# Gated cross-attention block: the last two pairs of heads of each batch kept in SBUF, loads of the stored heads issued elsewhere

**Trace summary.** The page is one execution under the profiler, slowest core; times in us unless marked ns, Lnnn a source line. Parts: engine busy times, 40 slices in busy tenths (PEclk is TensorE's granted clock), DMA queues, the critical chain, the costliest instruction groups (busy, mean ns, idle before and its releaser), DMA issues.

```text
span 390.0 us, 6227 instructions; the slowest of 8 cores (384.7 to 390.0 us)
## 1 busy us (share of the span) xinstructions
PE 371.7 (95%) x1974; PEld 317.1 (81%) x1974; DVE 276.9 (71%) x683; ACT 234.5 (60%) x559; POOL 157.6 (40%) x218
## 2 busy tenths in 40 slices
PE   5799999999999999999999999899968999999996
PEld 4577887999989998888888988678856887888885
DVE  4586867877797777465479876758738993869724
ACT  4444467888888886545488877975635442652520
POOL 1342234265545653403244465493716635142000
PEclk9899999999999999999999999999998999999999
DMA  7954533445664465312346548544395201001102
GB/s 174 322 148 108 137 87 79 116 113 153 168 179 123 113 177 163 87 49 55 82 103 167 143 105 265 166 123 121 84 246 125 86 2 27 0 2 54 55 0 108
DMA packets 31007, 44.97 MB, mean 115 GB/s; under 512 B 4224, under 2 KB 12160, under 8 KB 30976
## 3 DMA queue, kind: packets, MB, share of 16 engines
q1 hardware_dynamic: 30976, 44.58, 42.0%
HBM read 21.76 MB, written 6.03 MB: 71 GB/s over the span
## 4 chain that ended last, share of the span: by engine, by line
PE 69%; DVE 10%; DMA 7%; ACT 5%; issue 4%; POOL 2%; SPq 1%; DVEq 0%; ACTq 0%; POOLq 0%
PE job L555 17%; PE job L569 8%; PE score L649 7%; PE out L624 7%; PE out L649 7%; PE tr L601 7%; PE job L641 5%; PE score L587 4%; PE score L590 4%; DMA heads_raw<-heads 2%; DMA first_stage<-wv 2%; PE out L569 2%; DMA heads<-out_sb 2%; DVE mixed L1010 2%; ACT probs L782 1%
## 5 line engine op out<-in xcount | busy, mean ns | idle before, releaser
L1138 POOL TENSOR_SCALAR probs<-probs,inv_sums 128x256 f32<-128x256 f32 (+1 forms) x128 | 67.4, 539 | 122.1 <-DVE inv_sums L948 122.1
L782 ACT ACTIVATE probs<-probs,neg_max 128x256 f32<-128x256 f32 (+1 forms) x128 | 70.8, 558 | 19.4 <-DVE neg_max L941 19.1
L954 DVE TENSOR_TENSOR pT<-tr,pT 128x512 fp32r<-128x512 f32 (+1 forms) x96 | 53.0, 594 | 11.8 <-ACT pT L794 10.4
L941 DVE CUSTOM_DVE_ANT_0 probs<-score,band 128x256 f32<-128x256 f32 (+1 forms) x128 | 57.0, 481 | 2.8 <-PE score L590 1.8
L555 PE MATMUL job<-ctxT,wqk 128*128 128x512 f32 x192 | 53.3, 414 | 2.1 <-ACT ctxT L768 1.1
L794 ACT ACTIVATE pT<-tr 128x512 fp32r<-128x512 f32 (+1 forms) x96 | 45.2, 520 | 16.1 <-PE tr L601 16.0
L555 PE MATMUL job<-xT,wqk 128*128 128x512 f32 x180 | 47.2, 399 | 0.0
L601 PE MATMUL tr<-ident,probs 128*128 128x128 f32 x320 | 43.7, 274 | 2.4 <-DVE pT L954 1.6
L624 PE MATMUL out<-pT,v 128*128 128x256 f32 (+3 forms) x256 | 42.4, 308 | 0.8 <-issue 0.8
L555 PEld LDWEIGHTS job<-ctxT,wqk 128*128 128x128 f32 x192 | 34.4, 193 | 9.6 <-ACT ctxT L768 1.8
L601 PEld LDWEIGHTS tr<-ident,probs 128*128 128x128 f32 x320 | 36.7, 140 | 6.2 <-DVE pT L954 2.8
(11 more groups left out here) (130 smaller groups left out, 623.8 us busy)
## 6 DMA issues: line engine op xcount, KB each, us to landing
k_twice<-k_hi SPq DMA_DIRECT2D x64, 128.0 KB, 3.0
q_stack<-q_parts SPq DMA_DIRECT2D x64, 128.0 KB, 2.3
heads<-out_sb SPq DMA_DIRECT2D x15, 256.0 KB, 3.5
ring<-wk SPq DMA_DIRECT2D x9, 256.0 KB, 3.3
ring<-wq SPq DMA_DIRECT2D x9, 256.0 KB, 2.9
x<-x SPq DMA_DIRECT2D x8, 256.0 KB, 7.5
ring<-wo SPq DMA_DIRECT2D x8, 256.0 KB, 2.9
heads_raw<-heads SPq DMA_DIRECT2D x4, 512.0 KB, 5.6
```

Of the source, the lines that this page charges most:

```text
L782: act.activation(probs[:, h, score_span(i)], probs[:, h, score_span(i)], ACT.Exp, bias=neg_max[:, c:c + 1], scale=-1.0, accum_out=sums[:, ...
L941: nc.vector.tensor_tensor_reduce(out=probs[:, h, score_span(i)], in0=score_ps[h][:, 0:n], in1=band[:, at_key:at_key + n], scale=-(HEAD ** ...
L954: dve.tensor_tensor(pT[:, h, LO, first:first + n, :], tr_ps[h][:, 0:n * P].rearrange("p (n m) -> p n m", m=P), pT[:, h, HI, first:first + ...
L1138: pool.tensor_scalar(probs[:, h, score_span(i)], probs[:, h, score_span(i)], inv_sums[:, c:c + 1], 1.0, ALU.mult, ALU.mult).then_inc(norme ...
```

**Old kernel.**

| what | value |
|---|---|
| time, median of 3 runs | 393.39 us (392.04 to 393.64) |
| time of the profiled execution | 392.01 us |
| its span, slowest core (core 3) | 390.0 us |
| spans of the 8 cores | 384.7 to 390.0 us |
| PE busy | 371.7 us, 95% |
| DVE / ACT / POOL busy | 71% / 60% / 40% |
| DMA traffic | 44.97 MB, mean 115 GB/s |
| PE busy from 286 to 294 us | 4.37 of 8.00 us |
| PE busy from 236 to 250 us | 12.34 of 14.00 us |

**Reference program.**

```python
# x, ctx: (16, 512, 512) f32; 16 heads of 64; keys within 128 of the query
q, k, v = (layernorm(x) @ Wq), (ctx @ Wk), (ctx @ Wv)
scores = where(|i - j| > 128, -inf, q @ k.T / sqrt(64))      # per head
heads = softmax(scores) @ v                                  # (512, 16 * 64) per sequence
x = x + tanh(g_xattn) * (heads @ Wo)
y = layernorm(x); y_prev = shift_down_by_one(y)
r = sigmoid((mu_r * y + (1 - mu_r) * y_prev) @ W_r.T)
kk = (mu_k * y + (1 - mu_k) * y_prev) @ W_k.T
out = x + tanh(g_ffn) * r * (relu(kk) ** 2 @ W_v.T)
```

**Patch.** The outputs of each batch's last two pairs are written to buffers of their own (`first_kept`, `second_kept`) and never stored; the other six pairs of each batch go through DRAM as before. `first_kept` lies in the part of `x1` that `load_x_again` fills later, so this load now also waits for the last split of the first batch's heads. The first two loads of the first batch's heads stand ahead of `double_k(14)` instead of behind it, with a wait for the end of step 11; the first two of the second batch stand ahead of `load_x_again` instead of behind it. The split of a tile is now two instructions on ACT and two on DVE or POOL (six pairs, two pairs), and the projection sums its pairs in the order in which the steps computed them. The arena grows from 216 to 220 KB.

```diff
+KEPT = 2
+ORDER = [[p for p, of in STEPS if of == b] for b in range(BATCHES)]
+SPILLED = [s for s, (p, b) in enumerate(STEPS) if ORDER[b].index(p) < PAIRS - KEPT]
+LAST_OF = [max(s for s, (_, of) in enumerate(STEPS) if of == b) for b in range(BATCHES)]
...
-        heads_raw = at("heads_raw", 112 * KB, [P, 2, PAIRS, P])
+        heads_raw = at("heads_raw", 112 * KB, [P, 2, PAIRS - KEPT, P])
+        heads_kept = [at("first_kept", X1 + 8 * KB, [P, KEPT, N]), at("second_kept", 215 * KB + 512, [P, KEPT, N])]
...
+        def heads_of(s):
+            pair, b = STEPS[s]
+            if s in SPILLED:
+                return out_sb[:, SPILLED.index(s) % 2, :]
+            return heads_kept[b][:, ORDER[b].index(pair) - (PAIRS - KEPT), :]
...
             def load_x_again():
                 sp.wait_ge(scored, TILES * (LAST + 1))
+                sp.wait_ge(heads_lo, TILES)
...
             def load_heads(b, t):
                 n = TILES * b + t
                 if t == 0:
+                    before = SPILLED[:1 + max(m for m, s in enumerate(SPILLED) if STEPS[s][1] == b)]
                     for i in range(2):
-                        last_kept = max(s for s, (_, of) in enumerate(STEPS[:LAST]) if of == b)
-                        sp.wait_ge(stored[i], 16 * len([s for s in range(last_kept + 1) if s % 2 == i]))
+                        sp.wait_ge(stored[i], 16 * len(before[i::2]))
+                if n == 0:
+                    sp.wait_ge(pv_done, 2 * (LAST_OF_FIRST + 1))
                 if n >= 2:
                     sp.wait_ge(heads_lo, n - 1)
-                pairs = PAIRS if b == 0 else PAIRS - 1
-                sp.dma_start(heads_raw[:, t % 2, 0:pairs, :], heads[b, t, :, 0:pairs, :]).then_inc(heads_loaded[t % 2], 16)
+                sp.dma_start(heads_raw[:, t % 2, :, :], heads[b, t]).then_inc(heads_loaded[t % 2], 16)
...
-                if s < LAST:
-                    double_k(s + 1)
                 if s == LAST - 2:
                     load_heads(0, 0)
                     load_heads(0, 1)
+                if s < LAST:
+                    double_k(s + 1)
...
-                    store_heads(s - 1)
+                    if s - 1 in SPILLED:
+                        store_heads(s - 1)
                 else:
+                    load_heads(1, 0)
+                    load_heads(1, 1)
                     load_x_again()
-            load_heads(1, 0)
-            load_heads(1, 1)
...
-                for e in {None: range(PAIRS), 0: range(PAIRS // 2), 1: range(PAIRS // 2, PAIRS)}[half]:
+                for i in {None: range(PAIRS), 0: range(PAIRS // 2), 1: range(PAIRS // 2, PAIRS)}[half]:
+                    e = ORDER[b][i]
...
             def heads_hi_part(b, t):
...
-                near = b == BATCHES - 1
-                pairs = PAIRS - 1 if near else PAIRS
-                act.activation(heads_p[:, t % 2, HI, 0:pairs, :], heads_raw[:, t % 2, 0:pairs, :],
-                               ACT.Copy).then_inc(heads_hi, 1 if near else 2)
-                if near:
-                    act.wait_ge(pv_done, 2 * (LAST + 1))
-                    act.activation(heads_p[:, t % 2, HI, PAIRS - 1, :], out_sb[:, LAST % 2, t * P:(t + 1) * P],
-                                   ACT.Copy).then_inc(heads_hi, 1)
+                act.activation(heads_p[:, t % 2, HI, 0:PAIRS - KEPT, :], heads_raw[:, t % 2, :, :], ACT.Copy).then_inc(heads_hi, 1)
+                act.wait_ge(pv_done, 2 * (LAST_OF[b] + 1))
+                act.activation(heads_p[:, t % 2, HI, PAIRS - KEPT:, :], heads_kept[b][:, :, t * P:(t + 1) * P],
+                               ACT.Copy).then_inc(heads_hi, 1)
...
             def add_halves(s, h):
-                if h == 0 and s >= 2:
-                    dve.wait_ge(stored[s % 2], 16 * (s // 2))
+                if h == 0 and s in SPILLED and SPILLED.index(s) >= 2:
+                    dve.wait_ge(stored[SPILLED.index(s) % 2], 16 * (SPILLED.index(s) // 2))
```

More of the change, by code:

```diff
@@ L220, in program @@
 def program(nc, x, ctx_t, g_attn, g_mix, wq, wk, wv, wo, mix_w, mu_of, out):
-    heads = nc.dram_tensor("heads", (BATCHES, TILES, P, PAIRS, P), F32, kind="Internal").ap()
+    heads = nc.dram_tensor("heads", (BATCHES, TILES, P, PAIRS - KEPT, P), F32, kind="Internal").ap()
     with ExitStack() as es:
         KB = 1024
-        arena_bytes = 216 * KB
+        arena_bytes = 220 * KB
         arena = es.enter_context(nc.sbuf_tensor("arena", [P, arena_bytes // 4], F32))
@@ L302, in program @@
         relu = at("relu", 168 * KB + DT * (N + 2) * 4, [P, 2, N])
-        assert 172 * KB + DT * (N + 2) * 4 <= OUT_SB + N * 4 and LAST % 2 == 1
         gate = at("gate", X1 + 16 * KB, [P, TILES, D])
@@ L456, in store_heads @@
                 sp.wait_ge(pv_done, 2 * s + 2)
-                sp.dma_start(heads[b, :, :, pair, :].rearrange("t p n -> p t n"),
-                             out_sb[:, s % 2, :].rearrange("p (t n) -> p t n", n=P)).then_inc(stored[s % 2], 16)
+                sp.dma_start(heads[b, :, :, ORDER[b].index(pair), :].rearrange("t p n -> p t n"),
+                             heads_of(s).rearrange("p (t n) -> p t n", n=P)).then_inc(stored[SPILLED.index(s) % 2], 16)
             for c in range(9):
@@ L640, in project_out @@
                     for a, c in PRODUCTS:
-                        last = pe.matmul(proj_ps[t % 2][:, :], heads_p[:, t % 2, a, e, :], wo_p[e // 4][:, c, e % 4, :],
-                                         start=e == 0 and (a, c) == (HI, HI), stop=e == PAIRS - 1 and (a, c) == (LO, HI))
+                        last = pe.matmul(proj_ps[t % 2][:, :], heads_p[:, t % 2, a, i, :], wo_p[e // 4][:, c, e % 4, :],
+                                         start=i == 0 and (a, c) == (HI, HI), stop=i == PAIRS - 1 and (a, c) == (LO, HI))
                 if half != 0:
@@ L957, in add_halves @@
             def add_halves(s, h):
-                if h == 0 and s >= 2:
-                    dve.wait_ge(stored[s % 2], 16 * (s // 2))
+                if h == 0 and s in SPILLED and SPILLED.index(s) >= 2:
+                    dve.wait_ge(stored[SPILLED.index(s) % 2], 16 * (SPILLED.index(s) // 2))
                 dve.wait_ge(pv_half, 2 * s + h + 1)
                 dve.wait_ge(pv_full, 2 * s + h + 1)
-                dve.tensor_tensor(out_sb[h * HEAD:(h + 1) * HEAD, s % 2, :], out_ps[h][0:HEAD, :], low_half[h * HEAD:(h + 1) * HEAD, :],
+                dve.tensor_tensor(heads_of(s)[h * HEAD:(h + 1) * HEAD, :], out_ps[h][0:HEAD, :], low_half[h * HEAD:(h + 1) * HEAD, :],
                                   ALU.add).then_inc(pv_done, 1)
@@ L967, in heads_lo_part @@
                 hi, lo = (heads_p[:, t % 2, a, :, :] for a in (HI, LO))
[L968 to L974, removed]
+                far = PAIRS - KEPT
+                dve.tensor_tensor(lo[:, 0:far, :], heads_raw[:, t % 2, :, :], hi[:, 0:far, :].bitcast(F32), ALU.subtract)
+                dve.tensor_tensor(lo[:, far:, :], heads_kept[b][:, :, t * P:(t + 1) * P], hi[:, far:, :].bitcast(F32),
+                                  ALU.subtract).then_inc(heads_lo, 1)
             def residual(b, t):
@@ L1126, in heads_lo_part @@
                 hi, lo = (heads_p[:, t % 2, a, :, :] for a in (HI, LO))
-                pool.tensor_tensor(out=lo, in0=heads_raw[:, t % 2, :, :], in1=hi.bitcast(F32), op=ALU.subtract).then_inc(heads_lo, 1)
+                far = PAIRS - KEPT
+                pool.tensor_tensor(out=lo[:, 0:far, :], in0=heads_raw[:, t % 2, :, :], in1=hi[:, 0:far, :].bitcast(F32), op=ALU.subtract)
+                pool.tensor_tensor(out=lo[:, far:, :], in0=heads_kept[b][:, :, t * P:(t + 1) * P], in1=hi[:, far:, :].bitcast(F32),
+                                   op=ALU.subtract).then_inc(heads_lo, 1)
             def ln_rstd(b, t, step, ready):
```

**Forecast.** The prediction took PE, busy for 95% of the span, as the bound, so only its gaps could be won. Its terms, 5.3 + 0.7 - 0.3 = 5.7 us, gave 387.7 us, with a range of 385.2 to 390.8 us.

**After the run.** Faster: a run takes 1.5% less time than it did.

The kernel after takes 387.34 us (median of 5 runs, 387.19 to 387.98) against 393.48 us of the kernel before on the same chip (392.04 to 393.74). The ratio is 0.985, with a 95% interval of 0.982 to 0.987. Timed again, beside the last experiment on another chip, it was 0.986 (0.983 to 0.988). One of the 17 runs of the kernel before on that chip was in the slow state (436.72 us) and is left out of every figure here.

A forecast was written before the change was run, and what follows sets the result against it.

The forecast's parts named there:

- The two gaps that it named: PE's gap behind the last attention step, 5.3 us, and ACT's 1.55 us wait ahead of the first batch's first split.
- The gap behind the last step: Behind the last attention step: store off the path, load landed by 286.8 us, so PE's whole gap goes.
- 5.3 us for it: Behind the last step: PE's idle time and slow matmuls go, 5.3 us, and transposes, mixing and feed-forward move along.
- 0.7 us in the first batch: Ahead of the first batch's first split: ACT waits 1.55 us, load about half a step earlier, 0.7 us reaches PE.
- 0.3 us lost to the added split instructions: Splits of the heads: extra instructions lie mostly behind PE's work, 0.3 us taken off the gain.
- the ways to end slower: SP's wait for step 11, or the projection meeting an unsplit weight chunk, stalls PE: about 396 us; chance of slower 0.04.
- The rival: In SP's queue, the wait for step 11 holds up the key copies and PE stalls: about 396 us; chance of slower 0.04.

The follow-up runs named there:

- the last experiment: The kernel before with only the places of the first two loads of each batch's heads moved, no pair more kept: 394.83 us, 1.001 of before.

**Why the prediction was right, and where it was not.**

The main cause of the 1.5% is that the projection no longer waits for its heads to come back from DRAM, at two places. The first is step 14, taken from its first score product to that of step 15, where the first batch's heads are split: 15.1 us before, 13.5 us after in the median core. The second is called the join here, the stretch from the first transposes behind the last attention step to the second batch's first output product: 3.6 us before, 0.8 us after.

Two parts of the change work together in this. With the pairs kept and all loads at their old places the kernel took 0.990 of before (390.45 against 394.34 us); with the loads moved and no pair more kept it took 1.001 of before (394.83 against 394.38 us); with both, 0.985 and 0.986 in two timings. So keeping the pairs brings two thirds of the gain by itself. The new places bring nothing by themselves, and 0.4 to 0.5% once the pairs are kept. They are not useless in the traces, though: by themselves they shorten the join to 0.9 us, more than the kept pairs do by themselves (2.2 us), but lengthen step 13, the one before, by 3.8 us, because SP stands at a wait for a store ahead of copies that PE needs.

The predicted time, 387.7 us, is 0.4 us from the measured 387.34 us. That it came so close is in part luck. The two gaps that it named did close, but the terms were off in size, one effect was missing, and the errors made up for each other.

- **The gap behind the last step closes wholly.** Forecast: the store off the path, the load issued when the store had gone out and landed 6.94 us later, ACT then ruled by the end of the last step. Held: ACT starts on the loaded heads without any wait on all eight cores, and the join falls from 2.4 to 4.7 us to 0.8 us on every core.
- **5.3 us for it, gap and slow matmuls, with all that follows moving along.** This is the step that failed. On core 3, the slowest, the idle time and slow matmuls did go, 3.9 and 1.6 us, but 2.6 us were given back before the first feed-forward product. The largest part is a new wait of PE between two transposes, 1.62 us, for the last tile of xn: DVE has it late because POOL computes its scale (rstd) behind a weight chunk, for which ACT waited 2.47 us behind the transfers of the heads and of x. On the other seven cores this wait is 0.76 to 0.77 us; before, four of them had none there and three had 0.33 to 0.76 us. And the slow matmuls were not a cost of every core: on four of the eight, PE's first twelve products took 3.0 to 3.1 us also in the kernel before, on core 5 after 2.77 us of idle time. Net of what is given back the term measured 2.9 us on core 3 (3.87 us at the join, 0.96 us lost behind it) and 3.1 us by the medians of the cores (3.62 to 0.79 us, and 18.57 to 18.32 us behind it).
- **0.7 us in the first batch.** Mis-sized the other way. Only one core's trace was read, which showed ACT waiting 1.55 us. The median core wins 1.6 us in step 14, core 6 wins 3.5 us. With only this pair of loads put back behind the key copies of step 14 (`double_k`), step 14 was 15.1 us again and ACT waited up to 2.75 us for the load. Nor do the loads go out half a step earlier: on core 3 it is 3.5 us, counted from the start of step 13, which takes 12.5 us.
- **0.3 us lost to the added split instructions.** Right in size and wrong in its reason. From the start of step 15 to the first transposes every core takes 0.3 to 0.4 us longer. The second half of the projection now takes pairs 6 and 7 first, whose weight chunks are split last, and on every core PE's weight loads wait 0.4 to 0.5 us for one of them. The prediction had this wait only among the ways to end slower. In core 6's list of waits of PE's weight loads, 255 to 266 us, this stands (the engine that waited, for what, total, times, longest):

```profile
PEld job L657 <- POOL wo_second_parts L1130: 0.4, 1, 0.4
```

- **From one core to the time.** Not in the sum at all. The terms as measured on core 3 are 3.87 us (join) and 1.42 us (step 14) won against 0.96 us behind the join, 0.35 us between the two stretches and some 0.5 us in the rest lost, 3.5 us in all. The rest of its 5.2 us was there before step 14, 1.7 us, and nearly all of that before its first score matmul (43.2 against 41.7 us), where the change does nothing. What the sum lacked is that the waits made the cores uneven, and the slowest one counts. In the second timing (medians over the runs of each kernel) the mean of the eight cores fell from 388.6 to 384.0 us and the slowest from 392.4 to 385.9 us, 4.6 against 6.5 us. In the profiled runs core 6 lost 3.5 us more than now in step 14 and 3.0 us more at the join, and went from 389.8 to 383.5 us.
- **The rival, that a new wait in SP's queue ahead of the key copies makes it slower.** In the kernel after it does not occur: step 13 is as long as before (12.5 us in the median core). It is real, though. With the moved loads in the kernel that stores every pair but the last, SP stood 5.1 us at the store's semaphore, PE idled 5.56 us, and step 13 grew by 3.8 us in the median core. The second kept pair matters in the time: with one pair kept and the loads at their new places, a store is ahead of the second batch's load again, and the kernel took 0.994 of before. Its join was 0.8 to 1.1 us on five cores and 2.5 to 4.7 us on three.

Open: how much of the time the earlier loads of the first batch bring, as the run without them differs by less than its interval; what the kernel before would take with the second batch's loads alone moved, which may be a good part of the gain, since the join fell to 0.9 us without a kept pair more; and why the transfers land later on some cores than on others. Whether the cores disturb one another was not tried.

**What to carry to other kernels.**

When an intermediate goes out to DRAM and comes back, look at which of its parts is written last and read first: that one pays store and load in series. Here 12 of 15 pairs still go out and come back; what paid was the waits, not the 1.6 of 45 MB that are no longer moved. Move a dependent load ahead of other transfers only when nothing it must wait for is still under way, because in a queue that waits in order it takes everything behind it along. And read such a wait on all cores, not on the slowest alone: the time is set by the worst sum of waits, and evening them out is a gain that no single core's trace shows.

**What the runs showed of the hardware.**

An idle time of the same length did not always cost clock. In the kernel before, behind the last step, the timelines of PE on core 5 and then on core 6:

```profile
293.70 3.00 PE L641 MATMUL job<-wo_first_parts,heads_parts 128*128 128x512 f32 x12 [2.77 <-DVE heads_parts L973]
```

```profile
294.07 4.51 PE L641 MATMUL job<-wo_first_parts,heads_parts 128*128 128x512 f32 x12 [2.75 <-DVE heads_parts L973]
```

Twelve equal matmuls, 3.00 us after 2.77 us of idle time and 4.51 us after 2.75 us. On core 7 they took 4.61 us after only 2.01 us. The granted clock from 294 to 302 us was 1.00 on core 5 and 0.79 in the mean on core 6, so core 6 spent a part of that stretch at 1.2 GHz and the rest at 2.4 GHz.

A subtraction on DVE can take twice its time beside POOL. In the kernel after on core 3 (timeline of all engines):

```profile
285.21 0.96 DVE L980 TENSOR_TENSOR heads_parts<-heads_raw,heads_parts 128x768 fp32r<-128x768 f32 x1 [0.49 <-ACT heads_parts L827]
...
288.52 1.29 POOL L1130 TENSOR_TENSOR mix_wk<-ring,mix_wk 128x512 fp32r<-128x512 f32 x1 [6.81 <-ACT mix_wk L784]
...
288.80 1.83 DVE L980 TENSOR_TENSOR heads_parts<-heads_raw,heads_parts 128x768 fp32r<-128x768 f32 x1
```

The same instruction takes 0.96 us alone and 1.83 us when it starts 0.28 us behind one of POOL; it ends 0.82 us after POOL's. The Trainium skill, page "SBUF — State Buffer", section "SBUF: two separate sides", says that DVE and GpSimd share one pair of ports as an exclusive lock, which a DVE instruction with two SBUF inputs also needs beside a GpSimd one that reads SBUF, and that whoever starts first holds it to its end. The trace agrees, 1.83 against 0.96 us.

The time from issue to landing of one and the same pair of loads at the join varied from core to core by more than the size accounts for. Medians of the pair, by core (DMA issues, 274 to 292 us): 3.7 to 6.2 us in the kernel after (384 KB each), 3.9 to 8.5 us with one pair kept (448 KB each). It also depends on what was issued just ahead. With 448 KB each it was 6.2 to 7.5 us behind the four loads of x in the kernel before, and 3.6 to 5.5 us ahead of them in the same kernel with the loads moved.
